# A graph attention mask added by TensorE in the score bank instead of by GpSimd

## What was changed

The GpSimd addition `mask_scores` is gone. A bf16 copy of the identity is made once, and behind each spread transpose TensorE multiplies that identity with the mask of the same graph and accumulates the product into the same part of the score bank. ScalarE's relu and VectorE's `scores` then read masked values, and `scores` waits for `bent` directly. The spread waits until its mask has been made. TensorE's rounds up to 13 are now written out, because those that need this wait are known only outside the loop; the loop runs from round 14.

```diff
+        eye = sb("eye", [128, 128], BF16)
@@ gpsimd
-            def mask_scores(s):
-                if there(s):
-                    eng.wait_ge(bent, s + 1)
-                    if isinstance(s, int) and s < NG_FIRST:
-                        eng.wait_ge(mask_chain, 2 * s + 2)
-                    eng.tensor_tensor(out=v[:, :, :], in0=v[:, :, :], in1=mask[:, slot_of(s), :, :], op=ALU.add)\
-                       .then_inc(masked, 1)
...
-                mask_scores(t + 2)
...
             eng.wait_ge(init_chain, 2)
-            mask_scores(0)
+            eng.tensor_copy(eye[:, :], ident[:, :]).then_inc(eye_ready, 1)
@@ tensor, spread
                     wait(eng, pt_copied, s)
-                    for g in range(G):
-                        ins = eng.transpose(sp[:, g * N:(g + 1) * N],
-                                            sij[:, G + g:G + g + 1].to_broadcast([128, 128]), ident[:, :])
+                    if isinstance(s, int) and s < NG_FIRST:
+                        eng.wait_ge(mask_chain, 2 * s + 2)
+                    elif isinstance(s, int) and s < NG:
+                        eng.wait_ge(late_mask_done, s - NG_FIRST + 1)
+                    for g in range(G):
+                        eng.transpose(sp[:, g * N:(g + 1) * N],
+                                      sij[:, G + g:G + g + 1].to_broadcast([128, 128]), ident[:, :])
+                        ins = eng.matmul(sp[:, g * N:(g + 1) * N], eye[:, :], mask[:, slot_of(s), g, :],
+                                         start=False, stop=True, skip_group_check=True)
                     ins.then_inc(spread_ready, 1)
@@ tensor
             eng.wait_ge(const_ready, 2)
+            eng.wait_ge(eye_ready, 1)
             spread(0)
...
-            for t in range(-1, 2):
+            for t in range(-1, NG - 2):
                 step(t, t % 2)
-            two_by_two(eng, step, 2, STEPS - 2)
+            two_by_two(eng, step, NG - 2, STEPS - 2)
@@ vector, scores
-                    eng.wait_ge(masked, s + 1)
+                    eng.wait_ge(bent, s + 1)
```

More of the change, by code:

```diff
@@ L125, in first_network @@
         bent = sem("bent")
-        masked = sem("masked")
+        eye_ready = sem("eye_ready")
         score_chain = sem("score_chain")
```

## The computation

```python
mask = adjacency_matrix.astype(jnp.float32) + jnp.eye(n) > 0
for l in range(3):
    si = x @ attn_w[l, :d]
    sj = x @ attn_w[l, d:]
    scores = si[:, :, None] + sj[:, None, :] + attn_b[l]
    scores = jnp.where(scores >= 0, scores, 0.2 * scores)
    scores = jnp.where(mask, scores, -jnp.inf)
    attn = jax.nn.softmax(scores, axis=-1)
    agg = jnp.einsum('bij,bjd->bid', attn, x)
    h = layernorm(x + agg, g1[l], beta1[l])
    ff = gelu(h @ W1[l] + b1[l]) @ W2[l] + b2[l]
    x = layernorm(h + ff, g2[l], beta2[l])
```

## The kernel as it stood

| what | value |
|---|---|
| median of 3 runs | 1950.55 us (1949.03 to 1954.86) |
| time of the profiled execution | 1966.57 us |
| its span | 1964.7 us |
| TensorE matmul busy | 1762.6 us (90%), 10784 instructions |
| VectorE busy | 1603.7 us (82%) |
| ScalarE busy | 1319.2 us (67%) |
| GpSimd busy | 873.7 us (44%), 569 instructions |
| idle of TensorE before the up matmuls (L524), whole span | 38.3 us, of it 37.0 released by VectorE L697 |
| granted TensorE clock, mean | 0.93 |

### Profiler output for the unedited kernel

The page is one execution under the profiler, slowest core; times in us unless marked ns, Lnnn a source line. Parts: engine busy times, 40 slices in busy tenths (PEclk is TensorE's granted clock), DMA queues, the critical chain, the costliest instruction groups (busy, mean ns, idle before and its releaser), DMA issues. The chain is left out here.

```text
span 1964.7 us, 37634 instructions
## 1 busy us (share of the span) xinstructions
PE 1762.6 (90%) x10784; PEld 1254.9 (64%) x10784; DVE 1603.7 (82%) x4592; ACT 1319.2 (67%) x2794; POOL 873.7 (44%) x569
## 2 busy tenths in 40 slices
PE   4798899999999999999999999937899899899884
PEld 4566566667777777777777777625666666666652
DVE  5488888888888888888888888746788878888873
ACT  2586786777777777777777777524467666666764
POOL 2254564555555555555555555432323433433422
PEclk9898999999999999999999999976888888888887
DMA  8201100000000000001000000020100010010000
GB/s 288 74 17 33 32 6 11 5 0 0 0 0 0 0 0 0 0 0 32 0 0 0 0 0 0 1 65 17 33 28 28 27 53 27 27 53 11 11 22 33
DMA packets 49406, 45.84 MB, mean 23 GB/s; under 512 B 2400, under 2 KB 47760, under 8 KB 49360
## 3 DMA queue, kind: packets, MB, share of 16 engines
q1 hardware_dynamic: 48240, 42.52, 6.8%
q0 software_dynamic: 400, 1.97, 0.3%
q10 hardware_dynamic: 720, 0.81, 0.1%
HBM read 36.90 MB, written 8.39 MB: 23 GB/s over the span
## 5 line engine op out<-in xcount | busy, mean ns | idle before, releaser
L537 PE MATMUL bank<-w2h,gt 128*128 (+1 forms) x3072 | 570.7, 274 | 3.0 <-DVE b1c L611 3.0
L524 PE MATMUL bank<-ht,w1h 128*128 128x512 f16 x1536 | 464.2, 384 | 38.3 <-DVE gt L697 37.0
L423 ACT ACTIVATE gt<-bank,b1c 128x512 f16<-128x512 f32 x384 | 262.6, 684 | 293.7 <-PE bank L524 293.1
L537 PE MATMUL bank<-w2l,gt 128*128 (+1 forms) x1536 | 421.2, 274 | 0.0
L697 DVE TENSOR_TENSOR gt<-bank,gt 128x512 f16<-128x512 f32 x384 | 259.8, 687 | 109.8 <-ACT bank L425 109.7
L537 PEld LDWEIGHTS bank<-w2h,gt 128*128 128x128 f16 x3072 | 302.5, 98 | 59.9 <-DVE b1c L611 3.5
L273 POOL TENSOR_TENSOR rstd<-ve,half 128x4 f32<-128x4 f32 x96 | 97.7, 1018 | 513.4 <-DVE ve L662 403.3
L524 PE MATMUL bank<-ht,w1l 128*128 128x512 f16 x768 | 295.2, 384 | 0.0
L425 ACT ACTIVATE bank<-bank,b1c 128x512 f32<-128x512 f32 x384 | 251.1, 654 | 0.0
L524 PEld LDWEIGHTS bank<-ht,w1h 128*128 (+1 forms) x1536 | 147.8, 99 | 151.6 <-issue 47.1
L1017 POOL TENSOR_TENSOR n_rstd<-n_ve,half 128x4 f32<-128x4 f32 x64 | 80.2, 1254 | 367.4 <-DVE n_ve L1314 367.4
(11 more groups left out here) (180 smaller groups left out, 3583.7 us busy)
## 6 DMA issues: line engine op xcount, KB each, us to landing
xs<-in_x SPq DMA_DIRECT2D x16, 512.0 KB, 4.2
xin<-in_x SPq DMA_DIRECT2D x16, 512.0 KB, 4.2
out<-y SPq DMA_DIRECT2D x16, 512.0 KB, 3.3
adji<-in_adj SPq DMA_DIRECT2D x28, 256.0 KB, 3.3
xin<-in_L_gnn_W SPq DMA_DIRECT2D x8, 512.0 KB, 3.6
gt<-in_L_gnn_W SPq DMA_DIRECT2D x2, 1024.0 KB, 18.1
z<-in_adj SPq DMA_DIRECT2D x4, 256.0 KB, 8.6
hb<-in_L_gnn_W SPq DMA_DIRECT2D x1, 1024.0 KB, 9.0
```

The costliest lines, as they stand in the source:

```text
L423: eng.activation(gt[:, 0, m, :], hid[HID[m]][:, :], ACT.Gelu, scale=1.0 / WS, bias=b1c[:, l, m:m + 1]).then_inc(gh_done, 1)
L524: ins = eng.matmul(hid[HID[m]][:, :], w[:, l, k, m * 128:(m + 1) * 128], ht[own][:, a, k, :], start=(n == 0), stop=(n == 3 * KD - 1))
L537: ins = eng.matmul(pair(ff, g), gt[:, a, k, g * N:(g + 1) * N], w[:, l, k, :], start=(k == 0 and a == 0 and w is w2h and g % 2 == 0), stop ...
```

## Expected

The prediction took TensorE to set the pace in the first network's loop. To 1950.6 us it added 17 us, 16 for the masking matmuls and 1 for the start, with nothing for the removed addition: 1967.6 us, predicted as 1967, range 1957 to 1977.

## On the chip

New time over old: 1.0044, so close to no change.

| | before | after |
|---|---|---|
| median, 13 runs each | 1954.86 us (1949.03 to 1968.19) | 1964.99 us (1961.69 to 1968.14) |
| profiled execution's own time | 1966.57 us | 1962.64 us |
| span | 1964.7 us | 1960.8 us |
| TensorE matmul busy, instructions | 1762.6 us, 10784 | 1758.0 us, 10976 |
| GpSimd busy, instructions | 873.7 us, 569 | 816.4 us, 522 |

The kernel became slower by a ratio of 1.0044 (95% interval 1.0023 to 1.0064), that is 8.6 us (4.5 to 12.5) on 1954.9 us; the two medians are 10.1 us apart. The spans say the opposite, because the profiled execution of before lies near the top of its own range of times and that of after near the bottom. So the spans are no evidence here, and the profiles are compared stretch by stretch.

What follows compares the result with a forecast made beforehand.

Steps and rivals of the forecast that it cites:

- what was named: First network's loop: TensorE sets the pace, busy 396.4 of 400 us, so whatever is put into its stream should lengthen the round.
- the size of a masking matmul: Each round's four masking matmuls: 0.05 to 0.11 us each, 0.2 to 0.44 us a round, 10 to 21 us over 48; 16 taken.
- did not end last, and its removal gives about nothing inside the loop: First network's loop: GpSimd's 1.16 us addition ended at 706.90, VectorE's waiting operation began only at 708.41; removal gives about nothing.
- The 1 us for the start: Kernel start: TensorE waits for the mask and the bf16 identity before it spreads, adding 1 us.
- The named way to a time that is not slower: TensorE's 37.0 us of VectorE waits swallow the work, shorter score chain gives back: 1949 us; chance within 0.3% 0.13, faster 0.04.

## Review

### Why the prediction was right in sign and range, and forecast twice the loss

The forecast was 1967 us, 17 us slower, with a range of 1957 to 1977 us; the median was 1964.99 us, and by the ratio the kernel lost 8.6 us (4.5 to 12.5). That the time came out within 2 us of the forecast is in part luck: the sum started from a median of 3 runs of before, 1950.6 us, where 13 runs gave 1954.86 us, and this 4.3 us made up for half of the overestimate of the loss.

The main cause of the measured loss is what was named: four more matmuls of 128 columns in each round of a TensorE that has nothing to spare (397 of 400 us busy). In the loop a round grew from 24.66 to 24.90 us, 7.6 us over the last 33 rounds. With each masking matmul issued three times, a round took 25.34 us and the kernel 21.6 us more than the changed one, 0.056 us a matmul; at that price the 192 of the change cost 10.8 us. A kernel that added the mask on both engines had the same round in the loop (24.92 us), and one that added it nowhere the round of before (24.67 us), so in the loop GpSimd's addition was free and its removal gave nothing, as forecast.

Two terms of the sum were off, and both in the same direction. The first is the size of a masking matmul. It was bounded by 0.05 us, if only its columns count, and 0.11 us, if the alternation of two weight tiles leaves the next weight load exposed, and the sum took 16 us, the middle. Measured were 0.055 to 0.056 us, near the lower bound: the weight loads stayed hidden, and three such matmuls in a row cost as much apiece as one between transposes. That is 10.8 instead of 16 us.

The second is the step that the removed addition "did not end last, and its removal gives about nothing inside the loop", from which the sum set the removal to zero for the whole kernel. The judgement was made on one round of the loop and on the wait of `scores`, the VectorE operation that reads the masked tile. The addition also did harm without anyone waiting for its result. Where it started just before VectorE's `drop`, a 0.15 us operation on other tiles, `drop` took 1.1 us and ended with it. With the addition left out altogether the ratio was 0.9976 (0.9955 to 0.9997), and with the addition kept but started after `drop` it was 0.9974, so about 5 us of the kernel before (0.6 to 8.8) were the addition's harm, and removing the addition gave them back. That the collision is most of such harm is shown where it is frequent: with the rounds written out, moving the addition behind `drop` made the first 14 rounds 9.8 us shorter, 7.5 us of it in `drop` itself. In the profile of before only 3 `drop`s were held up, 2.5 us in sum, so for the looped kernel the share of the collision is argued.

Together that is 10.8 - 4.7 = 6.1 us, against 8.6 us measured, which is within the interval. What lies between is not settled. Taken as a difference of kernels with the rounds looped, TensorE's mask against no mask at all (1.0048 and 0.9976), the matmuls cost 14 us and not 10.8, but the two intervals leave over 5 us of play. A round whose mean clock was 0.94 was 1.4 to 1.9 us longer in these kernels, and this may be part of it; their number among eight early rounds, from one profiled execution of each kernel, follows no mask: one with no mask, two with the addition after `drop`, four in the changed kernel, four with the mask on GpSimd and the rounds written out, seven in before.

The 1 us for the start is neither shown nor refuted. TensorE did wait there for the first mask: its first transpose began at 19.4 instead of 15.5 us and the first `scores` at 23.5 instead of 21.5 us. The second `scores` began at 43.9 us, against 43.8 us in before and 42.8 us with no mask. TensorE's later waits for masks did not hold it: from the third group on its stream had no idle time before these transposes.

The named way to a time that is not slower, that TensorE's waits outside the full loop swallow the added work, did not come about. With TensorE's rounds looped in both, a kernel with TensorE's mask had early rounds 0.21 us longer than one with no mask (25.53 and 25.72 us against 25.32 and 25.51 us), where the full loop grew by 0.23 us. In the changed kernel these rounds grew by only 0.1 us (25.43 and 25.61 us); the writing out gave the rest back, and TensorE restarts 0.08 us sooner after its wait for VectorE when its rounds are written out (0.74 instead of 0.82 us from the start of the operation it waits for). What the forecast did not see at all is that the change has a second part with a price of its own. TensorE's rounds up to 13 written out, with the mask left on GpSimd, gave 1.0043, as much as the whole change. It is no cost of the code as such, since it disappears with the addition set behind `drop` (0.9974) and is absent in the changed kernel (written out 1.0044, looped 1.0048). The written-out rounds brought ScalarE's `bend`, which the addition waits for, 0.08 us forward against VectorE, as much as TensorE's restart, and 8 of 48 `drop`s were held up instead of 3. That two different causes come to the same 0.44% is a coincidence: the change as a whole escaped the collision that one half of it would have made worse.

### What to carry to other kernels

Where an engine is full, price added work by the distance between starts of neighbouring instructions of the same stream, and take the columns alone for small matmuls whose weights can load behind others: here 128 columns cost 0.056 us although one is recorded at 0.22 us. Before calling an operation of GpSimd free because nobody waits for it, look at what VectorE does while it runs, in more than one stage, for tiny operations that suddenly last as long as it does. When a change also rewrites a loop, time that part alone: a shift of 0.08 us cost as much here as the whole change.

### What the runs showed of the hardware

- A VectorE operation on 4 elements a partition, with two inputs in SBUF, took 1.10 us instead of 0.15 us when it started 0.09 us after a GpSimd addition of 512 elements, and ended 0.03 us after that one. When both started in the same hundredth of a microsecond, it took 0.15 us and the addition 1.18 instead of 1.16 us.
- bf16 matmuls of 128 columns that accumulate onto float32 transposes in the same part of a bank cost 0.055 to 0.059 us each, with a weight load of 0.10 us each hidden.
- After a wait for the same VectorE operation TensorE's next matmul began 0.82 to 0.83 us from that operation's start in looped code and 0.74 us in written-out code, in 11 of 11 waits of each of four profiles (with and without TensorE's mask).
- In the early rounds, where TensorE waited for VectorE about once a round, the granted clock fell to half (1.2 of 2.4 GHz) for parts of some rounds and not of others, in the same kernel: 27.4 and 29.2 us for neighbouring rounds. In the full loop it never fell.
